# One GpSimd pair made native in every third step, longer product rings, and another order of work for the first two tiles

**Profile.** One profiled execution on the slowest core, in us unless ns is written; L12 is line 12 of the kernel. 1 busy time (PEld: TensorE's weight loads), 2 busy tenths in 40 slices (PEclk: granted clock), 3 DMA queues, 4 the chain that ended last, 5 costly groups with the idle time before them and its releaser, 6 DMA issues.

```text
span 907.2 us, 10171 instructions
## 1 busy us (share of the span) xinstructions
PE 845.9 (93%) x3048; PEld 566.2 (62%) x3048; DVE 818.0 (90%) x716; ACT 622.8 (69%) x778; POOL 800.0 (88%) x454
## 2 busy tenths in 40 slices
PE   0169899999999999999999999999999999999999
PEld 0046566666666666666666666666666666666664
DVE  4158999999999999999999999999999999999990
ACT  1156777776877777768777777687777767877752
POOL 6569999999999999999999999999999999777761
PEclk9989999999999999999999999999999999999999
DMA  4666776765567566655666666556656766566100
GB/s 146 151 183 161 190 179 191 213 173 158 153 163 187 166 170 184 162 154 150 169 186 161 175 178 161 156 151 173 187 158 174 173 164 159 146 172 182 43 12 0
DMA packets 93626, 143.19 MB, mean 158 GB/s; under 512 B 26225, under 2 KB 29553, under 8 KB 93122
## 3 DMA queue, kind: packets, MB, share of 16 engines
q1 hardware_dynamic: 86850, 138.33, 55.6%
q0 software_dynamic: 6144, 3.16, 2.5%
q10 hardware_dynamic: 576, 1.05, 0.5%
HBM read 135.15 MB, written 10.49 MB: 161 GB/s over the span
## 4 chain that ended last, share of the span: by engine, by line
POOL 72%; PE 19%; issue 4%; DMA 3%; SPq 1%; ACT 0%; DVE 0%; ACTq 0%
POOL prod_lo L387 54%; POOL rows L380 18%; PE acc L443 6%; PE acc L465 4%; PE acc L454 4%; PE acc L455 4%; DMA x_dram<-x_sb 1%; DMA x_mix<-x_dram 1%; PE right L500 1%; DMA right_sb<-x_mix 1%; SPq L261 0%; PE pprod L508 0%; PE acc L508 0%; SPq L279 0%; SPq L273 0%
## 5 line engine op out<-in xcount | busy, mean ns | idle before, releaser
L387 POOL TENSOR_TENSOR prod_lo<-prod,prod_hi 128x1024 fp32r<-128x1024 f32 x256 | 612.0, 2405 | 50.1 <-ACT prod_hi L655 47.2
L590 DVE TENSOR_TENSOR prod<-right,left 128x1024 f32<-128x1024 f32 x416 | 490.1, 1216 | 56.9 <-DMA left<-x_dram 29.3
L454 PE MATMUL acc<-prod_hi,w_hi 128*128 128x512 f32 x768 | 308.9, 402 | 25.5 <-ACT prod_hi L655 25.5
L465 PE MATMUL acc<-prod_lo,w_hi 128*128 128x512 f32 x768 | 304.5, 478 | 9.3 <-POOL prod_lo L387 9.3
L443 PE MATMUL acc<-prod,w_full 128*128 128x512 f32 x640 | 303.5, 597 | 1.2 <-ACT z L678 1.2
L455 PE MATMUL acc<-prod_hi,w_lo 128*128 128x512 f32 x768 | 302.0, 393 | 0.0
L655 ACT CAST prod_hi<-prod 128x1024 fp32r<-128x1024 f32 x256 | 270.0, 1055 | 46.0 <-DVE prod L590 45.6
L380 POOL DMA_INDIRECT rows<-in_tables,idx x192 | 187.3, 976 | 36.8 <-issue 34.0
L465 PEld LDWEIGHTS acc<-prod_lo,w_hi 128*128 128x128 f32 x768 | 142.4, 189 | 113.8 <-issue 68.2
L454 PEld LDWEIGHTS acc<-prod_hi,w_hi 128*128 128x128 f32 x768 | 145.0, 189 | 66.3 <-issue 26.8
L443 PEld LDWEIGHTS acc<-prod,w_full 128*128 128x128 f32 x640 | 121.5, 190 | 92.7 <-issue 78.0
(11 more groups left out here) (37 smaller groups left out, 86.0 us busy)
## 6 DMA issues: line engine op xcount, KB each, us to landing
left<-x_dram SPq DMA_DIRECT2D x189, 256.0 KB, 5.0
right_sb<-y_dram SPq DMA_DIRECT2D x128, 256.0 KB, 4.4
right_sb<-x_dram SPq DMA_DIRECT2D x95, 256.0 KB, 4.5
left<-x_dram SPq DMA_DIRECT2D x96, 80.0 KB
right_sb<-x_mix SPq DMA_DIRECT2D x96, 80.0 KB
y_dram<-y SPq DMA_DIRECT2D x32, 128.0 KB, 2.3
rows<-in_tables,idx POOLq DMA_INDIRECT x192, 4.0
x_dram<-x_sb SPq DMA_DIRECT2D x32, 96.0 KB
```

The costliest lines, as they stand in the source:

```text
L387: nc.gpsimd.tensor_tensor(prod_lo[:, n % SPLIT_RING], prod[:, RING_NO[s, j] % RING], prod_hi[:, n % SPLIT_RING].bitcast(F32), ALU.subtract) \
L454: nc.tensor.matmul(acc, w_hi[:, 2 * w + e, :], hi, start=(j in (0, NP0) and e == 0), stop=False)
L465: last = nc.tensor.matmul(acc, w_hi[:, 2 * w + e, :], prod_lo[:, n % SPLIT_RING, e, :], start=False, stop=(final(s, j) and e == 1))
L590: nc.vector.tensor_tensor(prod[:, n % RING], r, two, ALU.mult).then_inc(multiplied, 1)
```

**Old kernel.**

| | us |
|---|---|
| median of 3 runs (907.32 to 909.35) | 907.37 |
| the profiled execution, its own time | 909.06 |
| its span in the profile | 907.2 |
| TensorE busy | 845.9 (93%) |
| VectorE busy | 818.0 (90%) |
| GpSimd busy | 800.0 (88%) |
| ScalarE busy | 622.8 (69%) |
| chain that ended last: GpSimd | 72% of the span |
| chain that ended last: TensorE | 19% of the span |

**Task.**

```python
e = stack([tbl_f[ids[:, f]] for f in range(48)], axis=1)      # 512 x 48 x 32
x0 = transpose(e, (0, 2, 1))                                  # sample, k, feature
cross = einsum('bkf,bkg->bkfg', x0, x0).reshape(B, K, 48 * 48)
z0 = relu(cross @ W0 + b0)                                    # 128 wide
y, direct0 = split(z0, 2, axis=2)                             # y feeds layer 1
cross = einsum('bkf,bkg->bkfg', x0, y).reshape(B, K, 48 * 64)
z1 = relu(cross @ W1 + b1)
z = concatenate([direct0, z1], axis=2).sum(axis=1)            # sum over k
h = relu(concatenate([z, dense_ctx], 1) @ W_top1 + b_top1)
h = relu(h @ W_top2 + b_top2)
out = h @ W_top3
```

**Change tried.** In steps 2, 5, ..., 26 the last pair (of kind P) is multiplied natively: no high part, no low part. `RING` goes from 6 to 8 and `SPLIT_RING` from 6 to 7. The second and third pairs change places. VectorE prepares the weights after the first tile's gathers have landed, and layer 1's first. TensorE runs 24 matmuls on weights, whose result is overwritten, after the first two transposes. SyncE's loads of tiles 0 and 1 are written out in another order: the second tile is saved right after the first, slot 5 of `left` comes last and has a semaphore of its own, and each right group of tile 1 is loaded when the one of tile 0 has been taken. The places where ScalarE takes the right groups of tile 1 and computes the first `y` move, and it issues the first store of `y` itself.

The diff, without the places where `KIND[j]` only becomes `kind(s, j)`:

```diff
 ROWS_BANK = 2
 
 
-PAIRS0 = [((0, 0), (1, 2)), ((0, 1), (3, 4)), ((1, 1), (1, 2)), ((1, 1), (3, 5)), ((2, 3), (MIX, 1))]
+PAIRS0 = [((0, 0), (1, 2)), ((1, 1), (1, 2)), ((0, 1), (3, 4)), ((1, 1), (3, 5)), ((2, 3), (MIX, 1))]
 PAIRS1 = [((NGX + b, NGX + b), (2 * i + 1, 2 * i + 2)) for b in range(NBY) for i in range(NA // 2)]
 PAIRS = PAIRS0 + PAIRS1
 NP0, NP1, NP = len(PAIRS0), len(PAIRS1), len(PAIRS)
...
 
 KIND = "PNPDPNPDPNDPNPDNP"
 assert len(KIND) == NP
+
+RELIEF, RELIEF_UNTIL = NP - 1, TILES - 4
+assert KIND[RELIEF] == "P"
+
+
+def kind(s, j):
+    return "N" if j == RELIEF and s % 3 == 2 and s < RELIEF_UNTIL else KIND[j]
+
+
 SPLIT = [j for j in range(NP) if KIND[j] != "N"]
-NATIVE = [j for j in range(NP) if KIND[j] == "N"]
+NATIVE = [j for j in range(NP) if KIND[j] == "N" or j == RELIEF]
 PLAIN_FIRST = NATIVE + SPLIT
-RING = 6
-SPLIT_RING = 6
+RING = 8
+SPLIT_RING = 7
 LEFTS = 3
 SLOTS = NA + 1
 
...
 DVE_SUM1 = 9
 
 
-START_RIGHT = {0: (0, 5), 1: (0, 5), 2: (0, 5), 3: (0, 5), 4: (1, 4), 5: (1, 4), 6: (1, 8), 7: (1, 8)}
+START_RIGHT = {0: (0, 5), 1: (0, 6), 2: (1, 3), 3: (1, 2), 4: (1, 4), 5: (1, 4), 6: (1, 8), 7: (1, 8)}
 START_ROWS_2 = (1, 5)
 START_X_2 = (1, 6)
-START_RELU0 = (0, 5)
+START_RELU0 = (1, 0)
+WARM = 24
 
 
 def right_place(t, g):
...
         x_saved = sem("x_saved")
 
         left_two = [sem(f"left_two{n}") for n in range(2)]
-        left_four = [sem(f"left_four{n}") for n in range(2)]
+        left_mid = [sem(f"left_mid{n}") for n in range(2)]
+        left_last = [sem(f"left_last{n}") for n in range(2)]
         left_mix = [sem(f"left_mix{n}") for n in range(2)]
         x_doubled = sem("x_doubled")
         landed = [sem(f"landed{g}") for g in range(NG)]
...
         def put_left(queue, t, a):
             queue.dma_start(left[:, t % LEFTS * SLOTS + 1 + a, :],
                             x_dram[t % LEFTS, U * a:U * (a + 1), :].unsqueeze(0).broadcast_to([V, U, COLS])) \
-                .then_inc((left_two if a < 2 else left_four)[t % 2], 16)
+                .then_inc((left_two if a < 2 else left_mid if a < NA - 1 else left_last)[t % 2], 16)
 
         def put_left_mix(queue, t, b):
             n = U * SHIFTS
...
             queue.dma_start(right_sb[n * b:n * (b + 1), g, :],
                             bass.AP(src.tensor, src.offset, [[COLS, U], [COLS, SHIFTS], [1, COLS]])) \
                 .then_inc(landed[g], 16)
+
+        def save_y(queue, t):
+            queue.dma_start(y_dram[t % 2], y[0:HID, t % 2, :]).then_inc(y_saved, 16)
 
         def put_right_y(queue, t, g):
             b = RIGHT[g][1]
...
             sp.dma_start(tbias2[:], bt2.rearrange("(p n) -> p n", p=P)).then_inc(small_in, 16)
             sp.dma_start(top3[:], wt3.rearrange("(p n) o -> p (n o)", p=P)).then_inc(small_in, 16)
 
-            for s in range(-2, TILES):
-                if s >= 0:
+
+            sp.wait_ge(x_stored, 1)
+            save_x(sp, 0)
+            sp.wait_ge(x_saved, 16)
+            put_right_x(sp, 0, 0)
+            put_left(sp, 0, 1)
+            sp.wait_ge(x_stored, 2)
+            save_x(sp, 1)
+            put_left(sp, 0, 3)
+            double_x(sp, 0)
+            put_left(sp, 0, 4)
+            put_right_x(sp, 0, 3)
+            sp.wait_ge(padded, 2)
+            for b in range(NBX):
+                put_left_mix(sp, 0, b)
+            sp.wait_ge(x_doubled, 16)
+            for b in range(NBX):
+                put_right_mix(sp, 0, b)
+            sp.wait_ge(x_saved, 16 * 2)
+            double_x(sp, 1)
+            sp.wait_ge(right_in[0], 1)
+            put_right_x(sp, 1, 0)
+            for a in (0, 1):
+                put_left(sp, 1, a)
+            sp.wait_ge(right_in[1], 1)
+            put_right_x(sp, 1, 1)
+            for a in (2, 3, 4):
+                put_left(sp, 1, a)
+            for b in range(NBX):
+                put_left_mix(sp, 1, b)
+            sp.wait_ge(right_in[3], 1)
+            put_right_x(sp, 1, 3)
+            sp.wait_ge(x_doubled, 16 * 2)
+            sp.wait_ge(right_in[2], 1)
+            for b in range(NBX):
+                put_right_mix(sp, 1, b)
+            for t in (0, 1):
+                put_left(sp, t, NA - 1)
+
+            for s in range(TILES):
+                if s:
                     sp.wait_ge(y_ready, s + 1)
                     if s >= 2:
                         for g in range(NGX, NG):
                             sp.wait_ge(landed[g], 16 * (s - 1))
-                    sp.dma_start(y_dram[s % 2], y[0:HID, s % 2, :]).then_inc(y_saved, 16)
-                    sp.wait_ge(y_saved, 16 * (s + 1))
-                    for g in range(NGX, NG):
-                        if s:
-                            sp.wait_ge(right_in[g], s)
-                        put_right_y(sp, s, g)
+                    save_y(sp, s)
+                sp.wait_ge(y_saved, 16 * (s + 1))
+                for g in range(NGX, NG):
+                    if s:
+                        sp.wait_ge(right_in[g], s)
+                    put_right_y(sp, s, g)
                 if s == 4:
                     sp.wait_ge(top_zeroed, 1)
                     sp.dma_start(top2[:], wt2.rearrange("(p n) c -> p n c", p=P)).then_inc(small_in, 16)
...
                     for g in range(NGX):
                         sp.wait_ge(landed[g], 16 * (old + 1) * (NBX if RIGHT[g][1] == "mix" else 1))
                     sp.wait_ge(left_two[old % 2], 16 * 2 * (old // 2 + 1))
-                    sp.wait_ge(left_four[old % 2], 16 * (NA - 2) * (old // 2 + 1))
+                    sp.wait_ge(left_mid[old % 2], 16 * (NA - 3) * (old // 2 + 1))
                     sp.wait_ge(left_mix[old % 2], 16 * NBX * (old // 2 + 1))
+                    sp.wait_ge(left_last[old % 2], 16 * (old // 2 + 1))
                 save_x(sp, t)
                 sp.wait_ge(x_saved, 16 * (t + 1))
-                if t == 0:
-                    put_right_x(sp, t, 0)
-                    put_left(sp, t, 1)
-                    double_x(sp, t)
-                    put_left(sp, t, 2)
-                    put_right_x(sp, t, 3)
-                    sp.wait_ge(padded, 2)
-                    for b in range(NBX):
-                        put_left_mix(sp, t, b)
-                    sp.wait_ge(x_doubled, 16)
-                    for b in range(NBX):
-                        put_right_mix(sp, t, b)
-                    put_left(sp, t, 5)
-                    continue
                 double_x(sp, t)
                 for g in (0, 1, 3):
                     sp.wait_ge(right_in[g], t)
                     put_right_x(sp, t, g)
                 if t >= LEFTS:
                     sp.wait_ge(multiplied, MULT[t - LEFTS + 1, NP - 1] + 1)
-                if t >= 2:
-                    sp.wait_ge(left_two[t % 2], 16 * 2 * (t // 2))
-                    sp.wait_ge(left_four[t % 2], 16 * (NA - 2) * (t // 2))
-                    sp.wait_ge(left_mix[t % 2], 16 * NBX * (t // 2))
+                sp.wait_ge(left_two[t % 2], 16 * 2 * (t // 2))
+                sp.wait_ge(left_mid[t % 2], 16 * (NA - 3) * (t // 2))
+                sp.wait_ge(left_mix[t % 2], 16 * NBX * (t // 2))
+                sp.wait_ge(left_last[t % 2], 16 * (t // 2))
                 for a in range(NA - 1):
                     put_left(sp, t, a)
                 for b in range(NBX):
...
 
             transpose(0)
             transpose(1)
-            pe.wait_ge(w_sum, 3)
+
+            pe.wait_ge(w_his, 1)
+            for n in range(WARM):
+                nc.tensor.matmul(acc1[:], w_hi[:, N0S, :], w_hi[:, N0S:N0S + COLS // C, :].rearrange("p n c -> p (n c)"),
+                                 start=True, stop=True)
+            pe.wait_ge(w_sum, 4)
             pe.wait_ge(w_his, 2)
             pe.wait_ge(w_los, 2)
             pe.wait_ge(w1_in, 32)
...
                     if 2 <= t < TILES and rows_place(t) == (s, j):
                         transpose(t)
                 if present(s, j):
-                    if KIND[j] == "N":
+                    if kind(s, j) == "N":
                         contract_plain(s, j)
                     else:
                         contract_high(s, j)
                 s, j = divmod(n - LOW_LAG, NP)
-                if present(s, j) and KIND[j] != "N":
+                if present(s, j) and kind(s, j) != "N":
                     contract_low(s, j)
 
             pe.wait_ge(small_in, 16 * 7)
...
                 .then_inc(padded, 1)
             nc.vector.memset(right_sb[3 * P // 4:, RIGHT.index(("x", "mix")), :], 0.0).then_inc(padded, 1)
             nc.vector.memset(h_in[:, 0, :], 0.0).then_inc(zeroed, 1)
+            nc.vector.memset(top1[:, 0, :], 0.0).then_inc(top_zeroed, 1)
             dve.wait_ge(zeroed, 1)
             dve.wait_ge(dense_t, 1)
             nc.vector.tensor_copy(h_in[0:DENSE, 0, :], acc0[0:DENSE, :]).then_inc(dense_c, 1)
...
             def by_factor(lo, n):
                 return factors[:, lo:lo + n].unsqueeze(2).broadcast_to([P, n, C])
 
+
+            dve.wait_ge(gathered[0], 16 * GATHERS)
```

(40 more changed lines are left out.)

**Forecast.** The prediction took GpSimd to pace the steady state, with TensorE about 0.5 us a step below and becoming the bound after the change. Its sum was 907.4 - 8.5 (native pairs) - 9 (start) = 890 us, range 884 to 897.

**After the run.** New time over old: 0.9846, so faster.

| | before | after |
|---|---|---|
| median of 4 runs, us | 907.75 | 893.87 |
| lowest to highest, us | 907.32 to 909.35 | 893.43 to 894.42 |
| ratio, 95% interval | | 0.9846 (0.983 to 0.9861) |
| span of the profiled execution, us | 907.2 | 892.2 |

The account below looks back on a forecast made before the run.

Parts of the forecast that it names:

- the native pairs: Steps 2, 5, ..., 26: 2.4 us off GpSimd, 0.33 us more on TensorE each; worked out as 9.7 us, taken as 8.5.
- the start: Before step 1's first low product: 5.83 us of GpSimd idle time vanishes, about 3 us go with first-tile delays; 9 us.
- GpSimd's idle 5.83 us ahead of step 1: GpSimd waits for the second tile's loads before step 1's first low product; sooner loads should remove all 5.83 us.
- The 3 us put on the first tile's gathers: Holding VectorE's weight work until the first rows are in removes a slow gather and two smaller delays, about 3 us.
- 0.52 us a step between the two engines: Steady state: TensorE's step is shorter than GpSimd's by this, counted over 24.4 steps from step 2 to 726 us.
- the bound passes to TensorE: Steady state: with nine low products taken off GpSimd, TensorE sets the pace; 24.4 x 0.52 - 9 x 0.33 = 9.7 us.
- the longer rings: Buffers throughout the kernel: they only keep the engines from stopping one another; no time of their own was given.
- The way to a slower kernel: Step 0: second-tile loads delay the mixed group by 10 us, TensorE's longer steps return half of 8.5; 913 us, slower 0.02.

**Why the prediction was right about the kernel and wrong about the native pairs.**

The forecast was 890 us (884 to 897), made of 9 us from the start and 8.5 us from the native pairs; the kernel took 893.9 us, 13.9 us less than before. It came out within the range because the start was sized right; the native pairs fell about 4 us short.

- The start, forecast at 9 us, gave 8.8 us when it was tried without native pairs (898.2 us beside 907.0 us before). Its size was right, its mechanism in part. The forecast put GpSimd's idle 5.83 us ahead of step 1 down to the second tile's loads, which now go out sooner. It vanished, and GpSimd's first low product there came 9.8 us sooner. But ScalarE's cast for that product had also stood behind an activation for which ScalarE waited 5.00 us, and behind a copy for which it waited 1.78 us for loads; the change puts the cast ahead of both (44.55 us in place of 59.39). The 3 us put on the first tile's gathers was 2.3 us: with the weights prepared beside them again the kernel took 896.1 us. The GPSIMD Engine Reference of the Trainium skill, in its section "Specifications", says that GpSimd shares its SBUF interfaces with VectorE and contends with VectorE instructions that have two SBUF inputs; the trace agrees, since before the change the gather of 2.82 us at 15.36 lay beside VectorE's 2.29 us subtraction at 15.07, both of whose inputs are in SBUF, and after it the same gather, alone, took 0.94. The slow gathers have moved and not gone: beside the weight work three gathers for later tiles now take 1.98, 1.29 and 2.23 us, where nothing waits for them yet.
- The native pairs, forecast at 8.5 us, gave 4.3 us on top of the start and 5.6 us without it. This is the term that was mis-sized. Its prices held: the 2.4 us that GpSimd saves in a native step, and TensorE's limit of 3 x 25.44 + 0.33 = 76.65 us in three steps (25.44 us a step when it sets the pace, 0.33 us for one native pair), which was reached (76.6 us) as soon as nothing else stood in the way. The working counted 0.52 us a step between the two engines where its own rows, 25.99 and 25.44 us, give 0.55; that makes 10.4 us of its 9.7 and is not the miss.
- The step that failed is "the bound passes to TensorE". It passed to TensorE for part of each cycle of three steps only. GpSimd can work ahead only as far as ScalarE casts ahead, and ScalarE runs one fixed list in which the activation of layer 0 stood behind pair 9. In the step after a native one ScalarE came there early, waited 1.64 us for TensorE (in step 18), and cast pair 11 late; GpSimd idled 1.75 to 1.82 us in each such step up to step 24 and so lost most of its 2.4 us. For the next 46 us it was again the slower engine at 25.95 us a step, and held TensorE up. Three steps took 77.2 us instead of 76.65. With that activation moved behind pair 11, and nothing else, the idle time was 0.16 us, TensorE held 89% of the chain and the kernel took 888.3 us. That is 898.2 - 888.3 = 9.9 us below the kernel without native pairs, beside the 9.7 us that the forecast had worked out before it took 8.5.
- The forecast let the longer rings keep the engines apart. They did nothing: with both at 6 the kernel took 893.7 us. With the activation behind pair 9, the distance between the engines was set by the place of a wait in an in-order list, not by the number of buffers.
- The way to a slower kernel, loads of the second tile that delay the first tile's mixed group, did not come about: the first low product of step 0 started at 40.05 us instead of 43.76.

The main cause of the 13.9 us is the start (8.8 us), then the native pairs (4.3 to 5.6 us); what kept these from 8.5 us is shown by the run with the moved activation. One thing stays open: how the part of the start that isn't the weights, some 6.5 us, divides among the order of loads, the second and third pairs' change of place and the moved copies and activation was not tried. An estimate from ScalarE's rows gives about 4.6 us to the last two: with the loads in time, but the cast behind the activation and the copies, GpSimd's first low product of step 1 would have started at 55.3 us and not at 50.7. The moved activation of the steady state was not tried in a kernel without native pairs either, but the traces leave it little to gain there: from step 2 to step 26 GpSimd, which sets the pace, waits for no cast, either in the kernel before or in the new one without native pairs.

**What to carry to other kernels.**

Relief given to a pacing engine in one step of several pays only if the engine can bank it. Follow its inputs back through every in-order list, and ask which of them stops for the engine that you want to make the new bound: here an activation two pairs too early cost more than half of the possible gain. The start held the same case: a cast stood behind an activation and a copy that it did not need. Longer buffers did not help against a wait that stands in an instruction list; moving it behind the work that others are waiting for did. Time won ahead of a steady state is kept as long as the same engine paces that state: without native pairs the lead was 11.4 us in step 2 and 12.2 us in step 26.

**What was not expected of the hardware.**

The granted clock in the profile read 0.50 from 35 to 45 us in the new kernel and 1.00 there without the 24 matmuls, yet the first matmuls took 0.76 and 0.63 us in both, against 0.39 later: they ran at the lower of the two clocks (1.2 GHz) either way. Without the 24 matmuls the granted clock read 1.00 over the whole execution, the slow matmuls from 39.77 to 43.59 us included. So after idle time a granted clock of 1.00 need not be the speed at which the next matmul runs; the length of a matmul tells. Nor did the 24 matmuls bring the faster clock sooner: the four native matmuls behind the first ones took 3.58 us with them and 2.53 us without. TensorE: Matmul & The Clock Gate of the Trainium skill, under "What's actually happening", calls the throttled clock the default that activity releases; the 0.63 us after 10.91 us of idle time agree with it.
